# First tile of a split-precision layer: sixteen k-tiles in two half-width passes against four in halves and twelve in full width

### What is the reference?

```python
B, N_FEAT, D = (2048, 32, 64); HID1, HID2, HOF = (1024, 512, 64)
gram = jnp.einsum('bnd,bmd->bnm', x, x)
pairs = gram[:, _IU, _JU]                       # 496 pairs of features
flat = x.reshape(x.shape[0], -1)                # 2048 x 2048
h = _batchnorm(jax.nn.relu(flat @ W1 + b1), g1, beta1)
h = _batchnorm(jax.nn.relu(h @ W2 + b2), g2, beta2)
hof = h @ W3 + b3
return jnp.concatenate([hof, pairs], axis=1) @ Wc + bc
```

### What was edited?

Four k-tiles of the first tile are run in two passes of 256 columns and the other twelve in one pass of 512 columns, so the first tile no longer takes two rounds of step numbers (tile numbers v fall by one). x comes in five pieces: two halves of k-tiles 0 to 3, then four k-tiles at a time. SyncE issues its loads in the order of use and takes all of the later pieces of x; ScalarE issues early ones only. The left columns of the next x are loaded once eight k-tiles are transposed, the right ones once all sixteen are. The pair matrix is filled on VectorE (two rows in one instruction, sixteen instead of 31 on GpSimd) behind k-tile 6, transposed behind k-tile 8, and its parts are ready at k-tile 12. The parameters are transposed behind k-tile 9. There are 15 warm-up products instead of 22, and one k-tile of the second tile is transposed ahead instead of three.

```diff
 HB = NT // 2
-HALVES = (slice(0, BLKS // 2), slice(BLKS // 2, BLKS))
-V_B = TILES + 1
+V_B = TILES
 V_END = V_B + TILES
 LAG = HL_SLOTS
-WARM_UP = 22
+WARM_UP = 15
 NC = NF * (NF - 1) // 2
-C_AT = KT - 6
-X_PART1_AT = 3
-X_PART2_AT = 8
-PAR_AT = 5
-WC_AT = 8
+HALF_K = HL_SLOTS
+HALVES = (slice(0, BLKS // 2), slice(BLKS // 2, BLKS))
+COLS = (slice(0, HB), slice(HB, NT))
+PARTS = tuple((k, k + 4) for k in range(0, KT, 4))
+PART_OF = [i for i, (lo, hi) in enumerate(PARTS) for _ in range(lo, hi)]
+W_WITH = {4: (5,), 5: (6,), 6: (7,), 7: (8,), 8: (9,), 9: (10,), 10: (11, 12), 11: (13,), 12: (14, 15)}
+TURN_WITH = {4: (6,), 5: (7,), 6: (8,), 7: (9,), 8: (10, 11), 9: (12,), 10: (13, 14), 11: (15,)}
+C_AT = HALF_K + 2
+C_TURN_AT = KT // 2
+C_ADD_AT = C_TURN_AT + HL_SLOTS - 1
+PAR_AT = C_TURN_AT + 1
+X1_LEFT_AT, X1_RIGHT_AT = 8, 12
...
 
-        def load_part(eng, half, part, quarters):
-
-            lo, hi = PARTS[part]
+        def load_part(eng, piece, quarters):
+
+            lo, hi = PARTS[max(piece - 1, 0)]
+            groups = HALVES[piece] if piece < 2 else slice(0, BLKS)
             wide = 32 * (hi - lo)
             for q in quarters:
-                eng.dma_start(x_raw[32 * q:32 * q + 32, HALVES[half], 32 * lo:32 * hi],
-                              x_v[0, :, HALVES[half], P * lo + q * wide:P * lo + (q + 1) * wide]
-                              ).then_inc(x_part[half][part], 16)
-
-        def load_x(eng, n, quarters, done, groups=slice(0, BLKS), cols=slice(0, NT)):
-
+                eng.dma_start(x_raw[32 * q:32 * q + 32, groups, 32 * lo:32 * hi],
+                              x_v[0, :, groups, P * lo + q * wide:P * lo + (q + 1) * wide]).then_inc(x_part[piece], 16)
+
+        def load_x(eng, n, quarters, done, cols=slice(0, NT)):
             for q in quarters:
-                eng.dma_start(x_raw[32 * q:32 * q + 32, groups, cols],
-                              x_v[n, :, groups, q * NT + cols.start:q * NT + cols.stop]).then_inc(done, 16)
-
...
+
             load_w1(0, 0)
-            load_part(sp, 0, 0, (0, 1))
-            for k in range(1, X_PART1_AT):
+            load_part(sp, 0, (1,))
+            for k in range(1, HALF_K):
                 load_w1(0, k)
-            load_part(sp, 0, 1, (0, 1))
-            for k in range(X_PART1_AT, X_PART2_AT):
+            load_part(sp, 1, (0, 1))
+            load_w1(0, HALF_K)
+            load_part(sp, 2, (0, 1))
+            for k in range(HALF_K + 1, 2 * HALF_K):
                 load_w1(0, k)
-            load_part(sp, 0, 2, (0, 1))
-            for k in range(X_PART2_AT, KT):
-                load_w1(0, k)
-                if k == WC_AT:
-                    sp.dma_start(wc_pairs, Wc[HO:HO + NC, :].rearrange("a o -> o a").to_broadcast([P, NC])
-                                 ).then_inc(c_loaded, 16)
-            for part in range(len(PARTS)):
-                load_part(sp, 1, part, (0, 1))
-            for i, v in enumerate((b1, g1, beta1)):
-                sp.dma_start(par_rows[i * K2:(i + 1) * K2, :],
-                             v.rearrange("(m p) -> m p", p=P)).then_inc(par_loaded, 16)
-            for i, v in enumerate((b2, g2, beta2)):
-                sp.dma_start(par_rows[3 * K2 + i * M2:3 * K2 + (i + 1) * M2, :],
-                             v.rearrange("(m p) -> m p", p=P)).then_inc(par_loaded, 16)
-
-            reload_x(sp, 1, 1, (0, 1), x_first, HALVES[0])
+            sp.dma_start(wc_pairs, Wc[HO:HO + NC, :].rearrange("a o -> o a").to_broadcast([P, NC])
+                         ).then_inc(c_loaded, 16)
+            for piece in range(3, len(PARTS) + 1):
+                load_part(sp, piece, (0, 2, 1, 3))
+                for k in range(*PARTS[piece - 1]):
+                    load_w1(0, k)
+                if piece == 3:
+                    load_parameters()
+
+            sp.wait_ge(w_hi, TILES)
             load_w1(1, 0)
             load_w1(1, 1)
-            sp.wait_ge(turned, KT + KT // 2)
-            load_x(sp, 1, (0, 1), x_left, HALVES[1], LEFT)
-            sp.wait_ge(turned, 2 * KT)
-            load_x(sp, 1, (0, 1), x_loaded, HALVES[1], RIGHT)
+            sp.wait_ge(turned, KT // 2)
+            load_x(sp, 1, (0, 1), x_left, LEFT)
             load_w1(1, 2)
             load_w1(1, 3)
 
             sp.wait_ge(c_split, 2)
-            for k in range(TILES, KT):
+            sp.wait_ge(par_turned, 1)
+            load_w1(1, 4)
+            load_w1(1, 5)
+            sp.wait_ge(turned, KT)
+            load_x(sp, 1, (0, 1), x_loaded, RIGHT)
+            for k in range(6, KT):
                 load_w1(1, k)
-            reload_x(sp, TILES - 1, TILES - 2, (0, 1))
-            reload_x(sp, TILES, TILES - 1, (0, 1))
...
-
-            def fill_c():
-
-                pool.wait_ge(pool_set, 7)
-                pool.wait_ge(c_loaded, 16)
-                at = 0
-                for i in range(NF - 1):
-                    n = NF - 1 - i
-                    pool.tensor_scalar(c_rows_of[:, i, i + 1:NF], wc_pairs[:, at:at + n], row_is[:, i:i + 1], None,
-                                       ALU.mult).then_inc(c_rows, 1)
-                    at += n
+            pool.memset(c_raw[:, :], 0.0).then_inc(pool_set, 1)
 
...
-            def hi_of_x(v, k, many, cols=slice(0, NT), first=False):
+            def hi_of_half(half, k, ready, done):
+                act.wait_ge(ready, k + 1)
+                act.copy(x_hl[:, k, 0, COLS[half]], turned_slot(True, k)[:, COLS[half]]).then_inc(done, 1)
+
+            def hi_of_x(v, k, many):
                 act.wait_ge(turned, v * KT + k + 1)
-                if not (first and k < HL_SLOTS):
-                    act.wait_ge(pe_steps, v * KT + k - HL_SLOTS + 1)
-                act.copy(x_hl[:, k % HL_SLOTS, 0, cols], turned_slot(many, k)[:, cols]).then_inc(x_hi, 1)
+                act.wait_ge(pe_steps, v * KT + k - HL_SLOTS + 1)
+                act.copy(x_hl[:, k % HL_SLOTS, 0, :], turned_slot(many, k)).then_inc(x_hi, 1)
 
...
-            for k in range(KT):
-                hi_of_w1(0, k)
-                if k in (0, 2):
-                    load_part(act, 0, 1 + k // 2, (2, 3))
-                if X_HALF1_AT <= k < X_HALF1_AT + len(PARTS):
-                    load_part(act, 1, k - X_HALF1_AT, (2, 3))
-                hi_of_x(0, k, True, slice(0, HB), first=True)
-            reload_x(act, 1, 1, (2, 3), x_first, HALVES[0])
-            for k in range(KT):
-                hi_of_x(1, k, True, slice(HB, NT))
-                if k == LEFT_AT:
-                    act.wait_ge(turned, KT + KT // 2)
-                    load_x(act, 1, (2, 3), x_left, HALVES[1], LEFT)
-                if k == KT // 2:
-                    act.wait_ge(turned, 2 * KT)
-                    load_x(act, 1, (2, 3), x_loaded, HALVES[1], RIGHT)
-                if k == KT - 2:
+            hi_of_w1(0, 0)
+            load_part(act, 2, (2, 3))
+            for k in range(HALF_K):
+                hi_of_half(0, k, turned_a, x_hi_a)
+                if k + 1 < HALF_K:
+                    hi_of_w1(0, k + 1)
+            for k in range(HALF_K):
+                hi_of_half(1, k, turned, x_hi)
+                if k == HALF_K - 2:
+                    hi_of_w1(0, HALF_K)
+            for k in range(HALF_K, KT):
+                hi_of_x(0, k, True)
+                for w in W_WITH.get(k, ()):
+                    hi_of_w1(0, w)
+                if k == X1_LEFT_AT:
+                    act.wait_ge(turned, KT // 2)
+                    load_x(act, 1, (2, 3), x_left, LEFT)
+                if k == X1_RIGHT_AT:
+                    act.wait_ge(turned, KT)
+                    load_x(act, 1, (2, 3), x_loaded, RIGHT)
+                if k == C_ADD_AT + 1:
                     act.wait_ge(c_built, 2)
                     act.copy(c_hl[:, 0, :], c_full[:, :, :].rearrange("p j e -> p (j e)")).then_inc(c_split, 1)
-            for k in range(W_AHEAD):
-                hi_of_w1(1, k)
+                if k >= KT - 3:
+                    hi_of_w1(1, k - KT + 3)
+            hi_of_w1(1, W_AHEAD - 1)
...
-            def tile1(v, pairs=None, cols=slice(0, NT), weights=None, reuse_banks=True, turn_constants=False):
-
-                for k in range(KT):
-                    hi, lo = x_hl[:, k % HL_SLOTS, 0, cols], x_hl[:, k % HL_SLOTS, 1, cols]
+            def half_tile(cols, hi_ready, lo_ready, done, first, weights=None):
+
+                for k in range(HALF_K):
+                    pe.wait_ge(hi_ready, k + 1)
+                    pe.wait_ge(lo_ready, k + 1)
+                    if weights is not None:
+                        pe.wait_ge(w_hi, weights * KT + k + 1)
+                        pe.wait_ge(w_lo, weights * KT + k + 1)
+                    for m in range(MT):
+                        wc = slice(m * P, (m + 1) * P)
+                        mm = three(ps[m][:, cols], w_hl[:, k, 0, wc], w_hl[:, k, 1, wc],
+                                   x_hl[:, k, 0, cols], x_hl[:, k, 1, cols], first and k == 0, False)
```

(225 more changed lines are left out.)

28 lines of the change are left out of this document (14 added, 14 removed).

### What did one profiled run look like?

How to read it: one execution, slowest core, us unless ns; L and a number is a source line. 1 busy time by engine, 2 the same in 40 slices (tenths; PEclk the granted TensorE clock), 3 DMA queues, 4 the chain that set the end, 5 groups by cost and what they waited for, 6 DMA issues and landing times.

```text
span 490.7 us, 7366 instructions
## 1 busy us (share of the span) xinstructions
PE 483.3 (98%) x2360; PEld 405.1 (83%) x2360; DVE 346.8 (71%) x592; ACT 167.7 (34%) x291; POOL 168.6 (34%) x154
## 2 busy tenths in 40 slices
PE   8899999999999999999999999999999999999996
PEld 8899888888888888888888888888888888888885
DVE  3896898799858986799879825843785574642576
ACT  4652733232222312353324222322433372342321
POOL 5895699954433444577970000000000000000000
PEclk9999999999999999999999999999999999999999
DMA  8999727700690049623940193078013000000000
GB/s 219 323 270 275 220 78 170 186 0 1 131 214 0 0 89 266 180 71 86 259 80 1 48 236 60 0 151 191 0 29 143 16 1 1 0 0 0 1 1 2
DMA packets 31636, 49.06 MB, mean 100 GB/s; under 512 B 2764, under 2 KB 11128, under 8 KB 31608
## 3 DMA queue, kind: packets, MB, share of 16 engines
q1 hardware_dynamic: 20368, 31.94, 25.8%
q10 hardware_dynamic: 11240, 16.78, 14.7%
HBM read 48.70 MB, written 0.01 MB: 99 GB/s over the span
## 4 chain that ended last, share of the span: by engine, by line
PE 92%; DMA 2%; DVE 2%; SPq 2%; issue 1%; ACT 0%; DVEq 0%; ACTq 0%
PE ps L539 29%; PE ps L540 29%; PE ps L541 28%; PE ps L565 3%; PE ps L566 3%; DMA h<-in_L_rec_W_dram 2%; SPq L270 1%; DVE x_hl L723 1%; SPq L247 1%; DVE sum_in L942 0%; PE ps L617 0%; DVE st L884 0%; ACT x_raw L525 0%; PE ps L651 0%; PE ps L656 0%
## 5 line engine op out<-in xcount | busy, mean ns | idle before, releaser
L539 PE MATMUL ps<-x_hl,w_hl 128*128 128x512 f32 (+1 forms) x576 | 212.3, 369 | 2.6 <-DVE x_hl L723 2.2
L540 PE MATMUL ps<-x_hl,w_hl 128*128 128x512 f32 (+1 forms) x576 | 211.7, 368 | 0.0
L541 PE MATMUL ps<-x_hl,w_hl 128*128 128x512 f32 (+1 forms) x576 | 210.8, 366 | 0.0
L539 PEld LDWEIGHTS ps<-x_hl,w_hl 128*128 128x128 f32 x576 | 108.4, 188 | 22.9 <-ACT x_hl L406 2.4
L541 PEld LDWEIGHTS ps<-x_hl,w_hl 128*128 128x128 f32 x576 | 108.6, 188 | 18.6
L540 PEld LDWEIGHTS ps<-x_hl,w_hl 128*128 128x128 f32 x576 | 108.5, 188 | 17.5
L406 ACT CAST x_hl<-xT 128x512 fp32r<-128x512 f32 (+1 forms) x96 | 55.9, 585 | 152.1 <-PE ps L541 81.0
L723 DVE TENSOR_TENSOR x_hl<-xT,x_hl 128x512 fp32r<-128x512 f32 (+1 forms) x96 | 70.2, 733 | 49.1 <-ACT x_hl L406 46.7
L362 POOL TENSOR_TENSOR w_hl<-h,w_hl 128x512 fp32r<-128x512 f32 x48 | 68.6, 1442 | 17.3 <-ACT w_hl L400 15.7
L723 DVE TENSOR_TENSOR x_hl<-h,x_hl 128x512 fp32r<-128x512 f32 (+1 forms) x48 | 40.8, 852 | 30.5 <-ACT x_hl L406 27.9
L368 POOL TENSOR_TENSOR xT<-xT,x_hl 128x512 f32<-128x512 f32 x32 | 44.0, 1375 | 37.8 <-DVE x_hl L723 36.6
(11 more groups left out here) (103 smaller groups left out, 353.3 us busy)
## 6 DMA issues: line engine op xcount, KB each, us to landing
h<-in_L_rec_W_dram SPq DMA_DIRECT2D x48, 256.0 KB, 6.6
x_raw<-in_r_x_dram SPq DMA_DIRECT2D x12, 1024.0 KB, 10.0
x_raw<-in_r_x_dram ACTq DMA_DIRECT2D x12, 1024.0 KB, 15.9
x_raw<-in_r_x_dram SPq DMA_DIRECT2D x8, 256.0 KB, 9.4
x_raw<-in_r_x_dram ACTq DMA_DIRECT2D x8, 256.0 KB, 10.4
x_raw<-in_L_rec_W_dram SPq DMA_DIRECT2D x1, 2048.0 KB, 9.1
x_raw<-in_r_x_dram ACTq DMA_DIRECT2D x8, 128.0 KB, 7.3
x_raw<-in_r_x_dram SPq DMA_DIRECT2D x8, 128.0 KB, 9.3
```

Source lines behind the costliest of these rows:

```text
L539: pe.matmul(acc, w_hi_ap, x_hi_ap, start=start, stop=False)
L540: pe.matmul(acc, w_hi_ap, x_lo_ap, start=False, stop=False)
L541: return pe.matmul(acc, w_lo_ap, x_hi_ap, start=False, stop=stop)
```

### How long did it take before?

| what | us |
|---|---|
| median of three runs (lowest, highest) | 492.5 (492.04, 495.02) |
| the profiled execution, its time | 492.41 |
| the profiled execution, its span | 490.7 |
| TensorE busy | 483.3 (98% of the span) |
| VectorE busy | 346.8 (71%) |
| GpSimd busy | 168.6 (34%) |
| ScalarE busy | 167.7 (34%) |

### Did it help?

New time over old: 1.0255, so slower.

The changed kernel took 504.89 us (median of four, 503.55 to 505.7) where the kernel before took 492.27 us in the same comparison: ratio 1.0255, 95% interval 1.0235 to 1.0275, so 12.6 us slower. The profiled execution has a span of 504.0 us instead of 490.7.

What follows compares the result with a forecast made beforehand. TensorE, busy 98% of the span, was taken as the bound, leaving only the first tile to gain: 2.9 + 0.8 + 0.5 = 4.2 us, less 0.8, so 3.4 us and 489.1 us, range 486.2 to 492.0.

Steps and rivals of the forecast that it cites:

- that the loads had room: First tile: after four k-tiles each lasts about 2.75 us instead of 1.4, so loads were expected to keep up.
- each load is asked for at a lower rate now: First tile after four k-tiles: about 2.75 us per k-tile, nearly twice the 1.44 us weight split; no separate gain given.
- the seam between the tiles would close: Between first and second tile: 0.8 us idle was to vanish because the next x is asked for much earlier.
- the clock to fall ahead of the first tile: Before the first x: 15 warm-up products leave TensorE idle about 2 us; first tile ends 2 us later, 494.5 us; slower 0.05.
- the gains inside it less the charges: First tile: 2.9 us starvation and 0.5 us from twelve full-width k-tiles, less 0.8 us for pair-matrix wait and early weight splits.
- The 2.9 us for starvation: First tile's first two eight-microsecond stretches: 25 matmuls of 256 columns lost, at 0.114 us each, to be regained.
- The pair matrix on VectorE: Behind k-tile 6 of the first tile: sixteen small products, a 2.04 us reduction and four scalings, about 6 us in all.
- what stood behind it: First tile, behind the pair matrix: VectorE 7 to 8 us ahead, less a transposition and split, a wait of 0 to 2 us.

### Why was the prediction wrong?

The main cause of the 12.6 us is that the second tile's x arrives too late. In the trace of the changed kernel VectorE transposes the first of it at 62.7 us, in the kernel before at 52.7 us; TensorE ends the first tile at 55.7 us and stands 12.8 us. In the profiled executions of the changed kernel and of five of the six variants of its loads, x at 62.7, 60.1, 59.1, 58.1, 56.2 and 52.2 us went with spans of 504.0, 501.1, 500.3, 499.0, 497.8 and 493.2 us: 10.8 us of span for 10.5 us of arrival. In the sixth, with the request for x moved ahead of two weight loads, x came at 62.7 us and the span was 503.5 us. The 493.2 us are the fastest of five executions of their kernel; in the median the best variant took 499.9 us, beside 492.2 us of the kernel before.

**The step that failed: that the loads had room.** The prediction said that each load is asked for at a lower rate now, and that the seam between the tiles would close because the next x is asked for much earlier. The first gave nothing and the second is wrong. The DMA share, the packets' time as a share of that of the 16 engines, was already 1.10, 1.09 and 1.15 between 8 and 32 us before the change and 1.17, 1.15 and 1.16 after it: the engines always had loads waiting, whatever TensorE used up per k-tile. When the second tile's x is there then hangs on how much is moved ahead of it, and at what rate. And that x is not asked for earlier: its first half was issued from 29.3 us before and from 29.8 us after, its last part from 40.0 us before, and from 41.8 (ScalarE) and 45.5 us (SyncE) after. Its right columns can only be overwritten when all sixteen k-tiles are transposed, at 39.7 us, and SyncE comes to them late: from 34.0 us on one weight issue took 5.4 us, which looks like a full queue, and from 40.6 to 44.25 us SyncE waited for the pair matrix, which the change had put in front of this request.

**Where the ten microseconds of arrival come from.** In the kernel before the engines had moved 13.98 MB when this x was there, at a mean of 265 GB/s; in the changed kernel 15.30 MB at 244 GB/s. The 1.32 MB more are 5.4 us at 244 GB/s; the lower rate is 13.98/0.244 - 13.98/0.265 = 4.5 us. That these make up the 10 us is no proof, as bytes divided by their mean rate are the time itself, and the split rests on one trace: another one of the same loads, with only TensorE kept busy in the pause, has 15.67 MB at 249 GB/s, by which the split is 6.8 and 3.4 us.

*The bytes.* The changed kernel lets SyncE issue four weight loads of the second weights, 1 MB, ahead of the right columns of x. With these behind the x, as in the kernel before, 14.38 MB had been moved when it was there, at 56.2 us, and the kernel took 500.45 instead of 504.89 us (ratio to the kernel before 1.0166, 1.0111 to 1.0220, against 1.0255, 1.0235 to 1.0275). So the place of this request is shown to cost some 4 us. Whether the megabyte does it or the time of asking is not taken apart, since the same edit took the request out from behind the wait for the pair matrix, and SyncE made it at 38.98 instead of 45.48 us. The request moved ahead of this wait and of two of the four weight loads went out 3.1 us sooner and the kernel took 502.27 us, 2.6 us less by the medians; the 0.5 MB at 244 GB/s are 2.1 us, so this fits with either.

*The rate.* In the traces, one for each kernel, it goes with the queues. With half of the first tile's later x back on ScalarE's queue the rate was 264 instead of 244 GB/s, and with the order of bytes put back as well 276 instead of 256; the kernel before with nearly all of the first tile's x on SyncE's queue fell from 265 to 256 GB/s and took 494.17 us, 2.1 us more (ratio 1.0042, 1.0014 to 1.0070). Row size has the smaller part: with all rows 2 KB instead of 512 B and 1 KB, and the first tile's data permuted, the rate was 258 instead of 244 GB/s and the time 2.8 us lower, with the requests some 4 us earlier as well, and the small rows put into the kernel before, which has two queues, cost nothing (492.02 us, ratio 0.9987, 0.9969 to 1.0005). The times bear the queues out less well than the traces: two queues alone took 499.3 to 506.4 us (median 502.41), two queues and the order 494.9 to 501.9 us (median 499.9), no better in the median than the order alone. So the place of the request is shown, as some 4 us. That x on one queue costs 2 us is shown in the kernel before and likely in the changed one; that it costs them by the lower rate is argued from single traces.

*What stays open.* No undone part brought the changed kernel's median under 499.9 us. The best of its profiled runs had x there at 52.2 us, no later than in the kernel before, and was still 2.5 us longer in span; of the slower runs of the same kernel only the times are known. Not tried by itself was the request for the next x in the steps of the kernel before, half of it at 29 us, a quarter at 35 and a quarter at 40, where the changed kernel has half at 30 to 33 and half at 42 to 46. Nor is it shown why the one-queue traces have fewer bytes a second while the engines' share is full in both.

The Trainium skill, DMA: Bandwidth & Descriptors, section "Issuing engines are not separate DMA queues", says that transfers from either issuing engine run on the same 16 DMA engines, and that issuing from several saves only sequencer time. The trace agrees on the shared engines: one queue alone fills them, with a share of 116% from 20 to 30 us. The sequencer's time is not small here: with half of the later x issued by ScalarE, SyncE asked for the right columns at 42.2 instead of 45.5 us. On the rate the traces differ from the page, at a full share in both: the changed kernel moved 244 GB/s with one queue and 264 with two. Only in the kernel before do the times bear this out, by 2 us; in the changed one they leave it open (502.41 us, ratio 1.0196, 1.0117 to 1.0276).

The Trainium skill, Perfetto Trace Analysis, section "DMA Optimizations", says that small transfers under 2 KB have a notable overhead each. The loads here are of 128 to 512 KB and only their rows are that small. Taken for rows, the changed kernel agrees in direction (2.8 us less with rows of 2 KB); in the kernel before, smaller rows cost nothing that was measured.

**The clock.** Behind the pause TensorE runs at 1.2 instead of 2.4 GHz: the granted clock is 0.54 at 60 to 64 us and 0.50 at 64 to 68 us, and the first matmuls of the second tile take 0.43 us each instead of 0.23. The rest of the program is 2.7 us longer than before. With products on a tile of ones in the pause the clock stayed at 1.00 and the span was 501.7 instead of 504.0 us, with x there 0.3 us later: 2.3 us back in the traces, and the second tile's first matmul to the end took 432.9 us, as in the kernel before (the times, 503.93 against 504.89 us, agree in direction only). A consequence of the late x, then, not a cause. A much shorter pause brought the clock down too: after 2.3 us, with two queues and the old order of the loads, it was 0.57 from 58 to 62 us. The prediction had expected the clock to fall ahead of the first tile if anywhere. It did not: with 15 warm-up products the first matmul started at 8.09 us (8.04 before) and the clock was 1.00.

The Trainium skill, TensorE: Matmul & The Clock Gate, section "Part 1: The HAM clock gate (the "warmup" mystery)", says that the idle state is half rate and activity releases it; the rows at 60 to 78 us agree: 0.54 and 0.50, then 0.70 as the mean of the ten microseconds in which it came back.

**What held in part.** The first tile did become shorter, if by less than said: it ends 1.4 us earlier, where the gains inside it less the charges came to 2.9 + 0.5 - 0.8 = 2.6 us. The 2.9 us for starvation, counted from missing matmuls between 8 and 24 us, were set high: TensorE's idle time in these 16 us was 1.0 + 0.5 = 1.5 us. It fell to 0.9 us, and starvation in part stayed: between 8 and 16 us TensorE issued 54 matmuls as before, and it waited 0.7 us near 13 us, where the first x of the second pass came in only at 12.9 us. The pair matrix on VectorE took 6.2 us, from 22.8 to 29.0 us (forecast about 6), and TensorE waited 1.0 us for what stood behind it (forecast 0 to 2). The error is nearly all at the seam, said to gain 0.8 us and losing 12.0. Of the 16.7 us between the forecast (3.4 us less) and the spans (13.3 us more), 12.8 are there, 2.7 behind it and 1.2 in the first tile.

### What carries over to other kernels?

When a pipeline's first stage is rearranged so that its compute needs data more slowly, sum the bytes that must land before the *next* stage and divide by the rate that the engines reach now; if their share is already over one, every byte put ahead of the next stage's input delays it. Compare the issue times of that input before and after: a buffer that is freed by columns is free only when the last column's reader is done. And look at what the issuer waits for and where it stands: moved past 6.4 us of waits and issues in the program, the request went out 3.1 us sooner.

### What did the hardware show that was not expected?

- Two queues moved more than one while the engines' share was full with either: 264 against 244 GB/s, 276 against 256, and 265 against 256 in the kernel before, in one trace each, where two traces of the same loads differ by 5 GB/s.
- The time on record of a packet is not its price. By 43, 74 and 112 ns for rows of 512 B, 1 KB and 2 KB, rows of 2 KB throughout should have saved 12 us of the engines; the x came 3.6 us sooner.
- Issues of 256 KB loads that took 0.6 us each at the start took 5.4 us (at 34.0 and at 46.6 us) with eight or nine earlier loads of the queue still to land.
- The size of the rows counts for the issuer: four loads of 256 KB took 6.79 us to issue with rows of 512 B and 1.85 us with rows of 2 KB, in one trace each.
- A pause of 2.3 us of TensorE, which had been busy since 31.1 us, was followed by a granted clock of 0.57 over four microseconds.
- With the engines' share full throughout, the rate of a five-microsecond stretch between 10 and 50 us lay between 214 and 340 GB/s in the kernels before and after.
